# Selective scan: one instruction for both channel halves; attention batches written out without a loop

**Trace summary.** The page is one execution under the profiler, slowest core; times in us unless marked ns, Lnnn a source line. Parts: engine busy times, 40 slices in busy tenths (PEclk is TensorE's granted clock), DMA queues, the critical chain, the costliest instruction groups (busy, mean ns, idle before and its releaser), DMA issues. The chain is left out here.

```text
span 4985.1 us, 108362 instructions
## 1 busy us (share of the span) xinstructions
PE 4078.7 (82%) x31331; PEld 2073.7 (42%) x31332; DVE 3372.5 (68%) x8359; ACT 2834.4 (57%) x5677; POOL 1991.9 (40%) x2605
## 2 busy tenths in 40 slices
PE   7399999899676676677986999995998599998698
PEld 3144444473222222222731322222995244444697
DVE  3388888646699989999447988984113588885112
ACT  7255555577555555554784877875332367676332
POOL 3000000002377777776040344445453526556452
PEclk9699999999899989999997999998999799999899
DMA  7622222102500000000063333331664533332566
GB/s 255 157 73 75 72 74 73 51 0 83 179 27 28 27 27 23 18 27 27 0 210 94 89 84 83 89 85 53 214 213 150 199 106 106 104 104 76 170 211 192
DMA packets 530989, 489.58 MB, mean 98 GB/s; under 512 B 160546, under 2 KB 468067, under 8 KB 530560
## 3 DMA queue, kind: packets, MB, share of 16 engines
q1 hardware_dynamic: 512496, 448.21, 30.4%
q0 software_dynamic: 18160, 37.42, 2.1%
HBM read 324.32 MB, written 161.09 MB: 97 GB/s over the span
## 5 line engine op out<-in xcount | busy, mean ns | idle before, releaser
L1560 ACT ACTIVATE p_probs<-p_t_ps 128x512 f32<-128x512 f32 (+1 forms) x2304 | 1149.3, 552 | 559.3 <-PE p_t_ps L1354 205.6
L2163 PE MATMUL p_y_ps<-p_prod,c_ident 128*128 128x512 f32 x1024 | 548.4, 661 | 307.1 <-DVE p_prod L2348 302.5
L1375 PE MATMUL p_o_ps<-p_probs,p_v_st 128*32 128x256 f32 (+3 forms) x8704 | 730.1, 409 | 6.8 <-ACT p_o_sb L1546 6.4
L1647 DVE TENSOR_REDUCE p_row_max<-p_s_ps 128x1 f32<-128x512 f32 x1024 | 641.4, 680 | 76.9 <-PE p_s_ps L1313 59.9
L2297 POOL TENSOR_TENSOR p_dbx<-p_dtx,p_b_sb 128x512 f32<-128x512 f32 x512 | 633.0, 1271 | 123.0 <-ACT p_b_sb L2194 122.7
L2339 DVE TENSOR_TENSOR_SCAN p_state<-p_da,p_dbx 128x512 f32<-128x512 f32 x512 | 599.0, 1207 | 88.2 <-ACT p_da L2232 70.6
L1344 PE MATMUL p_t_ps<-p_t_q,p_t_k 50*128 50x512 bf16 (+3 forms) x3072 | 515.4, 335 | 158.8 <-ACT p_probs L1560 74.1
L1313 PE MATMUL p_s_ps<-p_s_k,p_s_q 48*128 48x512 bf16 (+3 forms) x3072 | 485.4, 340 | 84.4 <-DVE p_row_max L1644 31.5
L1644 DVE CUSTOM_DVE_ANT_0 p_tried<-p_s_ps,p_s_bias 128x512 bf16<-128x512 f32 (+3 forms) x1024 | 449.5, 485 | 134.0 <-PE p_s_ps L1313 131.5
L1245 POOL TENSOR_TENSOR p_v_st<-p_v_raw,p_ones 128x128 f32<-128x128 f32 x192 | 87.7, 457 | 1084.3 <-PE p_o_ps L1375 1041.2
L1644 DVE CUSTOM_DVE_ANT_0 p_tried<-p_s_ps,c_mask_row 128x512 bf16<-128x512 f32 (+3 forms) x1024 | 449.8, 485 | 104.7 <-PE p_s_ps L1313 94.7
(11 more groups left out here) (297 smaller groups left out, 7041.8 us busy)
## 6 DMA issues: line engine op xcount, KB each, us to landing
p_wb<-in_w SPq DMA_DIRECT2D x142, 512.0 KB, 3.6
p_s_q<-stack_q SPq DMA_DIRECT2D x384, 96.0 KB, 2.2
p_s_k<-stack_k SPq DMA_DIRECT2D x384, 96.0 KB, 2.3
p_t_q<-stack_q SPq DMA_DIRECT2D x384, 96.0 KB
p_t_k<-stack_k SPq DMA_DIRECT2D x384, 96.0 KB
mamba_inputs<-p_out SPq DMA_DIRECT2D x17, 1536.0 KB, 5.6
p_inp<-mamba_inputs SPq DMA_DIRECT2D x17, 1536.0 KB, 6.8
p_raw<-routed_rows SPq DMA_DIRECT2D x142, 130.0 KB, 3.3
```

What stands on the lines that cost most here:

```text
L1375: mm = pe.matmul(o_ps[32 * j:32 * j + 32, at:to], v_st[:, g % 2, c, j, :], probs[:, g % 2, j, place[c] + at - first:place[c] + to - first] ...
L1560: act.activation(exps, tile, ACT.Exp, scale=scale).then_inc(expd, 1)
L1647: read = dve.tensor_reduce(found, scores, X, ALU.max)
L2163: pe.matmul(y_ps[:, h], w["ident"], prod[:, k_slot(n, h, RS)], start=(n == 0), stop=(n == STATE - 1)).then_inc(acc_mm, 1)
```

**Old kernel.**

- time, median of 3: 4988.71 us (4988.44 to 4996.14)
- profiled execution, time and span: 4987.17 us, 4985.1 us
- busy: PE, DVE, ACT, POOL: 82%, 68%, 57%, 40% of the span
- window 1360 to 2380 us (the scan): PE, DVE, ACT, POOL busy: 718.54, 924.00, 558.66, 733.23 us
- window 150 to 900 us (first attention): PE, DVE, ACT busy: 650.24, 609.98, 369.31 us
- instructions in the span: 108362

**Computes.**

```python
def _mamba_forward(...):                      # D_INNER = 256, D_STATE = 16
    ...
    def step(h, inp):
        dt_t, B_t, C_t, x_t = inp
        dA = jnp.exp(dt_t[..., None] * A[None])
        dBx = dt_t[..., None] * B_t[:, None, :] * x_t[..., None]
        h = dA * h + dBx
        y_t = jnp.sum(h * C_t[:, None, :], axis=-1)
        return (h, y_t)
    _, ys = lax.scan(step, h0, scan_in)
    y = jnp.moveaxis(ys, 0, 1) + Dp * xc
    y = y * _silu(z)
    return jnp.einsum('bti,di->btd', y, out_proj_w)
...
scores = jnp.einsum('bihd,bjhd->bhij', q, k) * SCALE      # each attention
attn = jax.nn.softmax(scores, axis=-1)
out = jnp.einsum('bhij,bjhd->bihd', attn, v)
...
x = x + _L0_attn_a_ref(_layernorm(x), ...)
x = x + _L0_ffn_ref(_layernorm(x), ...)
x = x + _L0_attn_b_ref(_layernorm(x), ...)    # the selective scan
x = x + _L0_ffn_ref(_layernorm(x), ...)
x = x + _L1_attn_a_ref(_layernorm(x), ...)
x = x + _L1_ffn_ref(_layernorm(x), ...)
x = x + _L1_attn_b_ref(_layernorm(x), ...)
x = x + _L1_ffn_ref(_layernorm(x), ...)
```

**Patch.** In `mamba_scan` the scan and the product with C each take both halves, 1,024 columns, in one instruction. The second half's first decay is a stored zero, which starts its scan anew. The rings become pairs: `da` 2 pairs in four PSUM banks, `dbx` 4, `state` 4, `prod` 2; C has one bank instead of two, and the outward product shares the bank of B. A product with C is issued behind the next state's scan, B is copied 2 states ahead instead of 3, and the copy comes behind the decays. In `attend` the loops of the DMA queue, TensorE, ScalarE and VectorE are written out.

```diff
--- before.py
+++ after.py
@@ -1213,7 +1213,7 @@
                     step(b, g)
             if rt:
                 rt.fill_spares(sp)
-            with sp.Fori(2, TO) as b:
+            for b in range(2, TO):
                 for g in range(4):
                     step(b, g)
             for g in range(4):
@@ -1450,7 +1450,7 @@
             for b in range(FROM):
                 for g in range(4):
                     step(b, b, g)
-            with pe.Fori(0, (TO - FROM) // UNROLL) as turn:
+            for turn in range((TO - FROM) // UNROLL):
                 for u in range(UNROLL):
                     for g in range(4):
                         step(UNROLL * turn + (FROM + u), FROM + u, g)
@@ -1589,7 +1589,7 @@
...
-            with act.Fori(0, (TO - FROM) // UNROLL) as turn:
+            for turn in range((TO - FROM) // UNROLL):
...
@@ -1731,7 +1731,7 @@
...
-            with dve.Fori(0, (TO - FROM) // UNROLL) as turn:
+            for turn in range((TO - FROM) // UNROLL):
...
@@ -2046,14 +2046,16 @@
 
 
 
-    R = 8
+    R = 4
     RS = 4
+    RP = 2
     RA = 2
     RB = 8
     AHEAD = 4
-    COPIED = 3
+    COPIED = 2
     AT = 4
     SKIP_AT = (9, 11)
+    OUT_AT = 4
     with core.phase() as ph:
         inp = ph.sb("inp", [P, 2, KINDS, T])
         bc = ph.sb("bc", [3 * BC, 2, T], BF16)
@@ -2064,12 +2066,13 @@
         dt, dtx = ph.sb("dt", [P, 2, 2, T]), ph.sb("dtx", [P, 2, 2, T])
         b_sb = ph.sb("b_sb", [P, RB, T])
         skip_w = ph.sb("skip_w", [P, 2, P])
-        dbx = ph.sb("dbx", [P, R, T])
-        state, prod = ph.sb("state", [P, RS, T]), ph.sb("prod", [P, RS, T])
+        dbx = ph.sb("dbx", [P, R, 2 * T])
+        state, prod = ph.sb("state", [P, RS, 2 * T]), ph.sb("prod", [P, RP, 2 * T])
         gated = ph.sb("gated", [P, 2, T])
-        da = ph.ps("da", [P, RA, T])
-        b_ps, c_ps = ph.ps("b_ps", [P, T]), ph.ps("c_ps", [P, 2, T])
-        y_ps, out_ps = ph.ps("y_ps", [P, 2, T]), ph.ps("out_ps", [P, T])
+        da = ph.ps("da", [P, RA, 2 * T])
+        b_ps, c_ps = ph.ps("b_ps", [P, T]), ph.ps("c_ps", [P, T])
+        y_ps = ph.ps("y_ps", [P, 2, T])
+        out_ps = b_ps
         loaded = [ph.sem(f"loaded{u}") for u in range(2)]
         select_loaded = ph.sem("select_loaded")
         rate_ready = ph.sem("rate_ready")
@@ -2092,8 +2095,8 @@
         added = ph.sem("added")
         block = ph.block()
 
-        def k_slot(n, h, ring=R):
-            return (2 * n + h) % ring
+        def half(h):
+            return slice(h * T, h * T + T)
 
         @block.sync
         def _(sp):
@@ -2118,7 +2121,7 @@
 
         @block.tensor
         def _(pe):
-            pe.sem_inc(acc_mm, RS)
+            pe.sem_inc(acc_mm, 2 * RP)
             pe.sem_inc(out_mm, 1)
 
             def inputs_loaded(b, u):
@@ -2134,38 +2137,51 @@
             def broadcast_c(b, u, n):
                 if n == 0:
                     inputs_loaded(b, u)
-                pe.wait_ge(prod_ready, RS - 4 + 2 * (STATE * b + n) + 2)
-                pe.matmul(c_ps[:, n % 2], w["select"][:, STATE + n], bc[:, u], start=True, stop=True
+                pe.wait_ge(prod_ready, RS + STATE * b + n)
+                pe.matmul(c_ps[:, :], w["select"][:, STATE + n], bc[:, u], start=True, stop=True
                           ).then_inc(c_mm, 1)
 
-            def outward(b):
+            def outward(b, follows=True):
+
                 pe.wait_ge(gated_ready, 2 + 2 * b + 2)
                 pe.wait_ge(added, b + 1)
+                pe.wait_ge(b_ready, 1 + (STATE * (b + 1) + OUT_AT + AHEAD + 1 if follows else STATE * (b + 1)))
                 for h in range(2):
                     mm = pe.matmul(out_ps[:, :], w["out_w"][:, h], gated[:, h], start=(h == 0), stop=(h == 1))
                 mm.then_inc(out_mm, 1)
 
+            def sums(b, n, first):
+                m = STATE * b + n
+                pe.wait_ge(prod_ready, RS + m + 1)
+                for h in range(2):
+                    if n == 0 and not first:
+                        pe.wait_ge(gated_ready, 2 * b + h + 1)
+                    pe.matmul(y_ps[:, h], w["ident"], prod[:, n % RP, half(h)], start=(n == 0), stop=(n == STATE - 1)
+                              ).then_inc(acc_mm, 1)
+
+            def next_b(b, u, n, last):
+                if n + AHEAD < STATE:
+                    broadcast_b(b, u, n + AHEAD)
+                elif not last:
+                    broadcast_b(b + 1, 1 - u, n + AHEAD - STATE)
+
             def sequence(b, u, first=False, last=False):
                 for n in range(STATE):
-                    if n + AHEAD < STATE:
-                        broadcast_b(b, u, n + AHEAD)
-                    elif not last:
-                        broadcast_b(b + 1, 1 - u, n + AHEAD - STATE)
+                    shared = n == OUT_AT + 1 and not first
+                    if not shared:
+                        next_b(b, u, n, last)
                     if n + 1 < STATE:
                         broadcast_c(b, u, n + 1)
                     elif not last:
                         broadcast_c(b + 1, 1 - u, 0)
-                    for h in range(2):
-                        k = 2 * (STATE * b + n) + h
-                        if n == 0 and not first:
-                            pe.wait_ge(gated_ready, 2 * b + h + 1)
-                        pe.wait_ge(prod_ready, RS + k + 1)
-                        pe.matmul(y_ps[:, h], w["ident"], prod[:, k_slot(n, h, RS)], start=(n == 0),
-                                  stop=(n == STATE - 1)).then_inc(acc_mm, 1)
+                    sums(b, n, first)
+                    if shared:
+                        pe.wait_ge(added, b + 1)
+                        next_b(b, u, n, last)
                     if n in SKIP_AT:
                         h = SKIP_AT.index(n)
                         pe.matmul(y_ps[:, h], skip_w[:, h], inp[:, u, h], start=False, stop=False)
-                    if n == 4 and not first:
+                    if n == OUT_AT and not first:
                         outward(b - 1)
 
             pe.wait_ge(select_loaded, 16)
@@ -2180,7 +2196,7 @@
                     sequence(2 * i + u, u)
             sequence(NB - 2, 0)
             sequence(NB - 1, 1, last=True)
-            outward(NB - 1)
+            outward(NB - 1, follows=False)
 
         @block.scalar
         def _(act):
@@ -2220,17 +2236,16 @@
             def sequence(b, u, last=False):
                 for n in range(STATE):
                     m = STATE * b + n
+                    act.wait_ge(scanned, R + m - RA + 1)
+                    for h in range(2):
+                        if n == 0:
+                            act.wait_ge(dt_ready, 2 + 2 * b + h + 1)
+                        act.activation(da[:, n % RA, h * T + h:h * T + T], dt[:, u, h, h:T], ACT.Exp,
+                                       scale=rate[:, h, n:n + 1]).then_inc(da_ready, 1)
                     if n + COPIED < STATE:
                         copy_b(b, n + COPIED)
                     elif not last:
                         copy_b(b + 1, n + COPIED - STATE)
-                    for h in range(2):
-                        k = 2 * m + h
-                        if n == 0:
-                            act.wait_ge(dt_ready, 2 + 2 * b + h + 1)
-                        act.wait_ge(scanned, R - RA + k + 1)
-                        act.activation(da[:, k_slot(n, h, RA)], dt[:, u, h], ACT.Exp, scale=rate[:, h, n:n + 1]
-                                       ).then_inc(da_ready, 1)
                     if last:
                         continue
                     if n == AT:
@@ -2251,7 +2266,7 @@
                     if n == AT + 6:
                         logarithm(b + 1, 1)
 
-            act.wait_ge(rate_ready, 1)
+            act.wait_ge(rate_ready, 2)
             for h in range(2):
                 magnitude(0, 0, h)
                 decayed(0, h)
@@ -2288,13 +2303,12 @@
             def sequence(b, u, last=False):
                 for n in range(STATE):
                     m = STATE * b + n
+                    pool.wait_ge(b_ready, 1 + m + 1)
+                    pool.wait_ge(scanned, m + 1)
                     for h in range(2):
-                        k = 2 * m + h
-                        pool.wait_ge(b_ready, 1 + m + 1)
                         if n == 0:
                             pool.wait_ge(dtx_ready, 2 * b + h + 1)
-                        pool.wait_ge(scanned, k + 1)
-                        pool.tensor_tensor(dbx[:, k_slot(n, h)], dtx[:, u, h], b_sb[:, n % RB], ALU.mult
+                        pool.tensor_tensor(dbx[:, n % R, half(h)], dtx[:, u, h], b_sb[:, n % RB], ALU.mult
                                            ).then_inc(dbx_ready, 1)
                     if n == AT + 7 and not last:
                         mend(b + 1)
@@ -2320,6 +2334,7 @@
             dve.sem_inc(dt_ready, 2)
             dve.wait_ge(soft, 1)
             dve.tensor_scalar(rate[:, :, :], rate[:, :, :], -1.0, None, ALU.mult).then_inc(rate_ready, 1)
```

(45 more changed lines are left out.)

**Estimate beforehand.** VectorE was taken to set the selective scan's pace. Scan -40 - 65 + 20 + 12 = -73 us, attentions -15, together -88, less 6 for unseen waits: -82 us, so 4907 us, range 4860 to 4955.

**Outcome.** Change in run time: -1.8%.

| | before | after |
|---|---|---|
| median of 8 runs | 4994.34 us | 4904.46 us |
| lowest to highest | 4988.44 to 4998.29 us | 4900.26 to 4908.34 us |
| profiled execution, span | 4985.1 us | 4899.9 us |
| ratio after to before | | 0.9822, 95% interval 0.9811 to 0.9832 |

The account below looks back on a forecast made before the run.

Parts of the forecast that it names:

- The merge: Selective scan, VectorE: same elements in half the instructions saves fixed costs, 0.08 us for each of 512 merges, -40 us.
- ScalarE's decay with a deeper ring: Selective scan: decay ring of two pairs lets ScalarE run a step ahead, removing 65 of VectorE's 70.6 us wait.
- GpSimd's late product behind the step size: Selective scan: the merged scan needs both last-state products, 1.27 us later than today's 0.19 us wait; +20 us over 16 batches.
- The outward product with one step: Selective scan: one step, not two, before VectorE wants the sum; four matmuls miss it by about 0.7 us, +12 us.
- Waits not seen: Whole change: 6 us taken off the -88 us gain for unseen waits of the new order, leaving -82 us.
- The attentions: Lost loop turns: four of 2.42 us in the second, about 10 us; some 26 in the others, perhaps 5; -15 us.
- The way to end slower, code that starves TensorE: Attentions: fetching straight-line code starves TensorE 3 us in about 40 batches, +120 us, about 5030 us; chance of slower 0.07.

**Why the prediction was right, and where its parts were off.**

The main cause of the measured -90 us is VectorE's sequence in the selective scan, which gave 65.5 us by the profiles: about half of it fixed cost of instructions (a step of two scans and two products started every 3.43 us, the merged one every 3.31 us, 31 us over 256 steps) and about half idle time (32 us less). Most of the rest is the loop of the second attention, 19.5 us.

Taken apart one by one, the 65.5 us are 31.5 for a jump back of VectorE's loop that no longer makes it stand still (the old kernel with this loop alone written out), 13 for the new rings and the new order (scans and products still in halves), and 21 for the merge. The shares depend on the order in which they are taken, and the scan's stretch moved by 10 and 13 us in two kernels in which only the attentions were changed, for a reason that is open; so the middle share above all is uncertain.

The time of 4904.5 us lies 2.5 us from the forecast 4907. Some of that is luck: the forecast of -82 us started from 4988.7 us, and beside the changed kernel the one before took 4994.3, so the change itself was 8 us larger; and some of the terms have other causes than the forecast gave them.

- **The merge, forecast at -40 us.** Right in kind, a third too large: 0.12 us a step is 0.06 us for each merge, not 0.08, -31 us before waits. With the scans and products split in two again, and VectorE's loop written out so that no turn came in, the kernel was 21 us slower by the profiles and 28 us by the times. It needs the new order too. With the merged instructions but each product straight behind the scan of its own state, a step took 3.46 us and the kernel 4940 us: the product waits for the end of its own scan (it starts 2.32 us behind the scan's start, and 2.20 with another scan between). That two half-wide scans ahead of two half-wide products had hidden this wait is an inference.
- **ScalarE's decay with a deeper ring, forecast at -65 of 70.6 us.** The wait fell to 17.0 us, 54 us less, but the ring is not the cause of all of it. This is the step that failed: the idle time was taken to belong to the engine that its row names. With nothing changed but VectorE's own loop in the scan written out, the old kernel became 31.5 us faster: the 13.1 us of waits for GpSimd went to nothing and 18.5 of the 70.6 us for the decay went too. At a turn of that loop, 508 instructions long, VectorE's sequencer (which reads its instructions) stood for 2.8 us behind its jump while instructions were fetched, and VectorE stood still for 2.04 us; the row blamed GpSimd's product, which had been done 3 us earlier. Behind the gap shown the next scan waited 1.09 us more for the decay. A batch with a turn took about 67 us; written out these five batches are 26.8 us shorter together, and where the other 4.7 us went is open. The new rings and the new order gave 13 us beyond that.
- **How the change freed the scan of its turns.** In two ways, of which either is enough. Merging made the body short, 253 instructions: its turns fetched nothing, and the sequencer went on 0.3 us behind the jump. And with products one state behind the scans, a body made 503 long again did fetch, and the sequencer stood for 2.9 and 3.1 us, but VectorE for only 0.16 and 0.28 us, and its two batches with a turn were at most 0.7 us longer. Only with a long body and the old order together did the gap come back, 2.06 us, with batches 2.2 us longer. The times of the jumps show why. In the new order the sequencer jumps 0.3 us behind the start of a scan, with the rest of that scan and a product still to run, 3.1 us of work. In the old order it has to wait for the last scan before it can issue the product, and jumps 0.1 to 0.2 us behind the product's start, with 1.1 us of work left for a stop of 2.8 us.
- **The Trainium skill** has the rule in Runtime: NRT & Kernel Launch, section Instruction fetch mechanics: a taken branch whose target lies outside the two blocks that an engine holds forces a fetch before execution can go on. The traces agree: long bodies fetch at a turn (45 packets in the scan's stretch before, 10 after), and VectorE's sequencer stands for 2.8 to 3.1 us behind such a jump and for 0.3 us behind the others. But the engine itself need not stand still (0.16 us with 503 instructions). The page gives VectorE room for 512 instructions, two blocks of 256, by which, as an estimate, the body of 508 fits only if it starts at the very head of a block, and one of 253 always; no run here moved a body.
- **GpSimd's late product behind the step size, forecast at +20 us.** Right: 0.19 us became 1.53 us in a batch. The line as a whole rose only from 13.1 to 18.8 us, because about 10 us of it had been the turns (five gaps of 2.0 to 2.1 us).
- **The outward product with one step, forecast at 0.7 us a batch.** Measured 0.72 us; VectorE's waits ahead of this addition rose from 2.1 to 12.5 us, by 10.4.
- **Waits not seen, forecast at +6 us.** One was real, and larger (17.0 us in all): the outward product shares B's bank, the next copy of B has to wait for the residual addition (4.57 us), and it stands ahead of the decays in ScalarE's queue. VectorE waits 1.23 us for them in each batch. With that copy moved behind the decays this wait was gone, and about 9 us by the profiles came of it, as GpSimd's wait grew by 7.
- **The attentions, forecast at -15 us.** Measured -17 us (-19.5 in the second, +1.3 and +1.2 in the others). The size was right by errors that cancel. The forecast had 4 turns of 2.42 us there and 5 us for the one-batch loops of the other two; there are 3 turns, each costs 6.1 to 7.5 us, and the others give nothing. Both engines fetch: TensorE's sequencer stands for 3.8 us at the first of these turns and VectorE's for 4.2, VectorE loses 3.62 us, and TensorE's granted clock is 0.57 for the next 12 us. The clock goes along with the cost: with only VectorE's loop in the scan written out, the same three turns cost 6.3, 3.8 and 3.7 us, at 0.57, 0.86 and 0.86 in the 12 us behind them. The one-batch loops had no gap to lose; written out, their batches are 0.03 to 0.1 us longer. With those loops made three batches long the kernel took 5002.5 us where it had taken 4986.0, with 4.7 to 5.6 us more at each turn.
- **The way to end slower, code that starves TensorE.** Not seen: the loss is 0.09 us a batch in the first two attentions.

**What to carry to other kernels.**

A loop's turn costs when its body is too long to be kept and the engine has little queued when it jumps; compare a batch with a turn in it with its neighbours before blaming the engine that a wait's row names, look whether that engine had not long been done, and look how long the sequencer's records stop behind the jump. Merging two instructions saves only a fixed cost, here 0.06 us each, and only if the consumer is moved behind another instruction; otherwise the wait for one's own result takes it back. A buffer shared to make room for a deeper ring brings its own wait, and in an in-order queue that wait delays whatever stands behind it.

**What the runs showed of the hardware.**

- A jump back either fetched or did not, by the length of the body. Behind it the sequencer went on after 0.3 us with 216 to 253 instructions on VectorE and about 1,020 and 1,310 on TensorE, and after 2.8 to 5.1 us with 397 to 742 on VectorE and about 2,670 to 3,910 on TensorE. Lengths between these were not tried.
- What such a turn cost in an attention did not grow with the body's length: the same three turns of the second attention (397 and about 2,670) cost 6.1 to 7.5 us in the kernel before, 3.7 to 6.3 us in the one with VectorE's scan loop written out and 4.8 to 6.0 us in the one with three batches a turn in all attentions; turns of 637 and 3,010 cost 5.3 to 5.4 us, of 742 and 3,910 4.7 to 5.6 us.
- Written-out code was not faster than a short loop: a batch of the first attention took 47.54 us written out, 47.45 us in a loop with a turn in every batch, and 47.16 us inside a three-batch body.
- Instructions are fetched in packets of about 16 KB on one queue (3.96 MB in 242 packets after) and 8 KB on the other (1.51 MB in 184), and the first queue's count rose from 149 to 242 as the attentions were written out. A packet of 16 KB comes for every 256 records of TensorE (weight loads included) in the written-out first attention, and one of 8 KB for every 128 of VectorE in its written-out scan, semaphore waits included.
